# Blockwise four-bit rounding on VectorE: arithmetic on the upper half-word of the quotient in place of seven 32-bit comparisons

## The chip, the cores and the metric

The kernel runs on all 8 cores of one Trainium2 chip. Each core computes a slice of the tokens, with no exchange between cores. The metric is the device time of one launch in microseconds (us), that of the slowest core.

## The reference

A batch of 2 sequences of 2048 tokens with 128 features goes through a chain of layers: a global attention with 16 heads of 8, a quantised gated feed-forward of width 352 (the layer of this change), two windowed attentions with feed-forwards, and six rotary layers. The quantised layer is

```python
def fp4_quant_dequant(x):            # blocks of 16 along the last dim
    scale = max(max(abs(xb)) / 6.0, 1e-12)
    xn = xb / scale
    idx = searchsorted([0.25, 0.75, 1.25, 1.75, 2.5, 3.5, 5.0], abs(xn))
    return [0, 0.5, 1, 1.5, 2, 3, 4, 6][idx] * sign(xn) * scale

x = x + fp4_linear(silu(fp4_linear(n, w_gate)) * fp4_linear(n, w_up), w_down)   # n = layernorm(x)
```

where `fp4_linear` rounds both its operands in this way before the product. So three things are rounded on each core: the weights once (1120 numbers in each of 128 partitions), the normalised tokens (x), and the hidden values after the gate (h).

## The kernel before, in words

The kernel is a sequence of passes, each a block with one hand-written instruction list per engine; engines meet only at semaphores and at the barrier between passes. Four passes matter here.

`split_qkv_pass` opens the kernel. At its end ScalarE takes Abs and Sign of the loaded weights (lines 725 and 726) into `ax` and `sg`, while SyncE waits for the attention operands that are still being loaded (line 807).

`full_attention_pass` is the global attention. After its last row of maxima, VectorE runs `round_weights` (line 1188): the weights are rounded there, before the last attention output (line 1183) is due. GpSimd multiplies the weights' signs by the half scale at line 1040.

`fp4_pass` (line 1321) is the quantised feed-forward. The core's 2048 tokens are worked in `NC` = 4 chunks of 512 (4 tiles of 128), in a software pipeline of six steps `c` = 0 to 5. Step `c` rounds the tokens of chunk `c`, gates and rounds the hidden values of chunk `c-1`, and adds the output of chunk `c-2`. In the row names, `fp_xn` are the normalised tokens, `fp_xq` the rounded ones, `fp_pg` and `fp_pu` the products for gate and up, `fp_gs` the silu, `fp_h` the hidden values, `fp_hq` the rounded ones, `fp_pt` and `fp_hqT` their transposes, `fp_py` the output. On VectorE a step is, in this order:

- `gated` of tiles 0 and 1 of chunk `c-1` (line 1539);
- `normalise` of chunk `c` (line 436), then the rounding of x: `fp4_levels` and line 1556, 512 numbers in each partition;
- the moments of chunk `c+1` (lines 424, 427), while there is one;
- `gated` of tiles 2 and 3 of chunk `c-1`;
- the rounding of h: `fp4_levels` and line 1572, 1408 numbers in each partition;
- the addition of chunk `c-2` to X (line 1578).

On TensorE a step is the gate and up products of tiles 0 and 1 of chunk `c-1` (lines 1408, 1412), the transposes and down products of chunk `c-2` (lines 1387, 1397), the gate and up products of tiles 2 and 3, and the transposes of the rounded tokens (line 1444). On ScalarE it is silu of tiles 0 and 1 (line 1459), Abs and Sign of x (lines 1483, 1484), the copies of the transposed hidden values (lines 1466, 1467), silu of tiles 2 and 3, the square root, Abs and Sign of h (lines 1504, 1505), and the copy of the transposed tokens (line 1508). GpSimd multiplies each sign tile by the half scale (line 1520). SyncE loads the weights of the following passes (`prefetch`) and waits for them at the pass's end.

`fp4_levels` (line 1292) is the rounding itself: the block maximum (1297), scale, half scale and reciprocal (1299 to 1302), the quotient of the absolute value (1305), then seven comparisons with the midpoints, each fused with an addition or a doubling (1308 to 1317). All are on 32-bit floats, with a drain between dependent instructions. The last multiplication with the signed half scale follows in the caller:

```python
nc.vector.tensor_scalar(lev, ab, 5.0, 2.0, ALU.is_gt, ALU.mult)
nc.vector.tensor_scalar(up, ab, 1.75, None, ALU.is_gt)
for mid in (3.5, 2.5):
    dve.drain()
    nc.vector.scalar_tensor_tensor(out=lev, in0=ab, scalar=mid, in1=lev, op0=ALU.is_gt, op1=ALU.add)
```

After the four chunks comes the windowed attention, whose first VectorE work needs X.

Of the kernel before, what the change touches and what calls it, by code (L numbers as in the profile page):

```python
# [606 lines left out]
def split_qkv_pass(nc, R, x, Vc, scratch, stacks, w, const, moves, fp4):  # L607
# [5 lines left out]
    with ExitStack() as ctx:  # L613
# [196 lines left out]
def full_attention_pass(nc, Vc, AO, scratch, stacks, const, fp4):  # L810
# [19 lines left out]
    with ExitStack() as ctx:  # L830
# [158 lines left out]
        def _(pool):  # L989
# [302 lines left out]
def fp4_levels(nc, dve, x, xabs, nb, b, halved, absed):  # L1292


    ab, lev, up = b["ab"][:, 0:nb, :], b["lev"][:, 0:nb, :], b["up"][:, 0:nb, :]
    bm, sc, rc, hs = (b[n][:, 0:nb] for n in ("bm", "sc", "rc", "hs"))
    nc.vector.tensor_reduce(bm, x, AX.X, ALU.max, apply_absolute_value=True)
    dve.drain()
    nc.vector.tensor_scalar(sc, bm, 1.0 / 6.0, 1e-12, ALU.mult, ALU.max)
    dve.drain()  # L1300
    nc.vector.tensor_scalar(hs, sc, 0.5, None, ALU.mult).then_inc(halved, 1)
    nc.vector.reciprocal(rc, sc)
    dve.drain()
# [10 lines left out]
    nc.vector.scalar_tensor_tensor(out=lev, in0=lev, scalar=2.0, in1=up, op0=ALU.mult, op1=ALU.add)
    for mid in (1.25, 0.75, 0.25):
        dve.drain()
        nc.vector.scalar_tensor_tensor(out=lev, in0=ab, scalar=mid, in1=lev, op0=ALU.is_gt, op1=ALU.add)
    dve.drain()


def fp4_pass(nc, R, fp4, const, prefetch=()):
# [5 lines left out]
    with ExitStack() as ctx:  # L1327
        k = Kit(nc, ctx, "fp_")
        wg, wu = k.sb("wg", [P, F0]), k.sb("wu", [P, F0])
        wd = k.sb("wd", [P, 3, D])  # L1330
        buf = {"ab": k.sb("ab", [P, CH * NBH, FB]), "lev": k.sb("lev", [P, CH * NBH, FB]),
               "up": k.sb("up", [P, CH * NBH, FB])}
        for n in ("bm", "sc", "rc", "hs"):
            buf[n] = k.sb(n, [P, CH * NBH])
        sg = k.sb("sg", [P, CH * NBH, FB])
        ax = k.sb("ax", [P, CH * NBH, FB])
        st, mv = k.sb("st", [P, CH, 6]), k.sb("mv", [P, CH, 2])
# [172 lines left out]
        @block.gpsimd  # L1510
        def _(pool):

            def step(c, p):

                for sign, hv, out, t, d, nb in ((signs_x, halved_x, signed_x, sgx, c, CH * NBX),
                                                (signs_h, halved_h, signed_h, sg, c - 1, CH * NBH)):
                    if has(d, NC):
                        pool.wait_ge(sign, upto(d))
                        pool.wait_ge(hv, upto(d))
# [3 lines left out]
            lagged(NC, 2, 2, step)  # L1523

        @block.vector
        def _(dve):
# [15 lines left out]
            def step(c, p):  # L1542
                if c >= 2 and has(c - 1, NC):
                    gated(c - 1, (0, 1))
                if has(c, NC):
                    src = R[:, c * CH:(c + 1) * CH, :]
                    dve.wait_ge(rooted, upto(c))
                    dve.wait_ge(signs_x, upto(c - 1))
                    normalise(nc, dve, xn, src, mv, sd, rs).then_inc(n_in, 1)
                    dve.drain()  # L1550
                    fp4_levels(nc, dve, blocks(xn[:, :, :]), axx[:, :, :], CH * NBX, buf, halved_x,
                               lambda: dve.wait_ge(absed_x, upto(c)))

                    dve.wait_ge(signed_x, upto(c))
                    dve.wait_ge(x_ps, upto(c - 1))
                    nc.vector.tensor_tensor(out=blocks(xq[:, :, :]), in0=buf["lev"][:, 0:CH * NBX, :],
                                            in1=sgx[:, :, :], op=ALU.mult).then_inc(xq_sb, 1)
                if c == 0:
                    tokens_moments(1)
                if has(c - 1, NC):  # L1560
                    if c == 1:
# [4 lines left out]
                    dve.drain()
                    fp4_levels(nc, dve, blocks(h[:, :, :]), ax[:, :, :], CH * NBH, buf, halved_h,
                               lambda: dve.wait_ge(absed_h, upto(c - 1)))

                    dve.wait_ge(signed_h, upto(c - 1))  # L1570
                    dve.wait_ge(t_ps, upto(c - 2, CH))
                    nc.vector.tensor_tensor(out=blocks(hq[:, :, :]), in0=buf["lev"][:, :, :],
                                            in1=sg[:, :, :], op=ALU.mult).then_inc(hq_sb, 1)
                    dve.drain()
# [1086 lines left out]
```

## Time and profile before

| | us |
|---|---|
| median of 3 runs | 1988.56 |
| lowest and highest of them | 1984.68, 2162.33 |
| the profiled execution's own time | 1982.52 |
| its span (slowest core, core 2) | 1980.7 |
| VectorE busy | 1510.7 (76% of the span) |
| TensorE busy | 1676.0 (85%) |
| ScalarE busy | 1395.5 (70%) |

The span runs from the first to the last instruction of the slowest core; the 1.8 us between it and the execution's own time lie around the program. Busy shares are averages over passes with different limits, so the pass that a change touches has to be read by itself.

### The profile page before, as it was taken

To read this page: it belongs to the slowest core of one execution; us is meant where nothing else is said; L and a number is where in the kernel's file an instruction comes from. 1 tells how busy PE (TensorE), PEld (TensorE's weight loads), DVE (VectorE), ACT (ScalarE), POOL (GpSimd) and SP (SyncE) were. 2 spreads that over 40 slices of the span, in tenths; PEclk is the share of its full clock that TensorE was granted. 3 is DMA by queue.
4 is the path that set the end of the run, shared out by engine and by line. 5 is a ranking of instruction groups with operands and counts; after the bars stand their busy time and mean duration, and the time that the engine had idled before them with its cause. 6 is when DMAs were issued, how large, how long until landed. Compare 5 with 4: busy or idle time off the path is not lost. (4 is left out here: it accounts for less than half of the span.)

```text
span 1980.7 us, 49068 instructions; the slowest of 8 cores (1968.4 to 1980.7 us)
## 1 busy us (share of the span) xinstructions
PE 1676.0 (85%) x18781; PEld 948.6 (48%) x18781; DVE 1510.7 (76%) x2793; ACT 1395.5 (70%) x2104; POOL 874.7 (44%) x1323
## 2 busy tenths in 40 slices
PE   4699999999999995435999659955999999999996
PEld 2122222222222223224888547743677677777775
DVE  5699999999999966885555435535899798999893
ACT  2168888888888894323666427753789798999895
POOL 3465555556655520100000220004877676777770
PEclk9579999999999997677999879987999999999998
DMA  3200001000000003100000230001010101010000
GB/s 103 66 2 2 3 2 35 2 2 28 10 2 2 2 2 81 59 0 1 3 3 3 51 66 2 2 20 51 8 37 23 36 13 47 17 43 24 2 3 8
DMA packets 71504, 43.00 MB, mean 22 GB/s; under 512 B 39564, under 2 KB 66640, under 8 KB 70504
## 3 DMA queue, kind: packets, MB, share of 16 engines
q1 hardware_dynamic: 70696, 39.08, 7.7%
q8 instruction: 150, 2.46, 0.5%
q10 hardware_dynamic: 576, 0.79, 0.1%
q14 instruction: 82, 0.67, 0.1%
HBM read 34.17 MB, written 5.57 MB: 20 GB/s over the span
## 5 line engine op out<-in xcount | busy, mean ns | idle before, releaser
L1161 DVE TENSOR_REDUCE fa_mxb<-fa_pM 128x1 f32<-128x512 f32 x896 | 560.4, 680 | 41.4 <-PE fa_pM L1065 29.6
L1140 ACT ACTIVATE fa_pexp<-fa_pS 128x1024 f32<-128x1024 f32 x512 | 495.7, 1025 | 85.7 <-PE fa_pS L1103 80.3
L1065 PE MATMUL fa_pM<-A_kst,A_qst 51*128 51x512 bf16 x896 | 309.5, 402 | 24.4 <-DVE fa_mxb L1161 17.3
L1116 PE MATMUL fa_pO<-fa_pexp,A_vst 128*32 128x512 f32 x2048 | 274.0, 606 | 0.1
L1103 PE MATMUL fa_pS<-A_qst,A_kst 51*128 51x512 bf16 x1024 | 245.6, 384 | 7.8 <-ACT fa_pair L1135 4.0
L2489 POOL TENSOR_TENSOR D_qc<-D_qc,D_qs 128x256 f32<-128x256 f32 x256 | 209.6, 844 | 53.5 <-DVE D_qs L2374 48.6
L1065 PEld LDWEIGHTS fa_pM<-A_kst,A_qst 51*128 51x128 bf16 x896 | 75.6, 94 | 303.1 <-DVE fa_mxb L1161 290.2
L2075 PE MATMUL D_pj<-D_wqk,D_xs 128*128 128x512 f32 x256 | 137.0, 620 | 7.8 <-DVE D_xs L2362 5.9
L2541 POOL TENSOR_TENSOR D_qn<-D_qc,D_rc 128x512 f32<-128x512 f32 x128 | 130.5, 1051 | 6.9 <-issue 6.9
L1015 POOL TENSOR_TENSOR fa_excess<-fa_pair 128x512 f32<-128x512 f32 (+1 forms) x128 | 127.9, 999 | 10.2 <-ACT fa_pair L1135 0.7
L1103 PEld LDWEIGHTS fa_pS<-A_qst,A_kst 51*128 51x128 bf16 x1024 | 56.7, 94 | 131.0 <-ACT fa_pexp L1140 85.8
L2374 DVE TENSOR_TENSOR D_qc<-D_pj,D_rot_q 128x512 f32<-128x512 f32 x128 | 87.6, 684 | 37.1 <-ACT D_sq L2233 25.0
L2255 ACT COPY D_band<-D_pT 32x512 f32<-32x512 f32 x160 | 98.5, 616 | 3.3 <-issue 1.0
L587 POOL TENSOR_TENSOR C_f_x<-C_f_xn,C_g 128x256 f32<-128x256 f32 x8 | 5.8, 727 | 196.1 <-DVE C_f_xn L436 196.1
L2122 PE MATMUL D_pO<-D_band,D_v 128*64 128x128 f32 x1024 | 88.4, 295 | 4.5 <-ACT D_band L2255 2.3
L1001 POOL CAST fa_mpart<-fa_mx 128x4 bf16<-128x4 f32 x64 | 12.4, 194 | 176.4 <-DVE fa_mx L1168 176.4
L2233 ACT ACTIVATE D_sq<-D_pj 128x512 f32<-128x512 f32 x128 | 77.0, 602 | 18.1 <-PE D_pj L2075 17.7
L1135 ACT COPY fa_pair<-fa_pS 128x1024 f32<-128x1024 f32 x64 | 65.2, 1019 | 34.5 <-PE fa_pS L1065 33.3
L1116 PEld LDWEIGHTS fa_pO<-fa_pexp,A_vst 128*32 128x32 f32 x2048 | 40.6, 108 | 98.1 <-issue 73.4
L2082 PEld LDWEIGHTS D_pt<-ident,D_qn 128*128 128x128 f32 x512 | 62.7, 141 | 51.8 <-issue 51.2
L2374 DVE TENSOR_TENSOR D_qs<-D_pj,D_rot_q 128x512 f32<-128x512 f32 x128 | 86.8, 679 | 0.0
L2381 DVE TENSOR_REDUCE D_ss<-D_sq 128x8 f32<-128x512 f32 x128 | 86.2, 674 | 0.0
(309 smaller groups left out, 3657.7 us busy)
## 6 DMA issues: line engine op xcount, KB each, us to landing
D_wqk<-L_ffn_Wqkv SPq DMA_DIRECT2D x6, 1024.0 KB, 6.6
A_qst<-max_rows SPq DMA_DIRECT2D x256, 0.8 KB
D_wv<-L_ffn_Wqkv SPq DMA_DIRECT2D x6, 512.0 KB, 7.1
D_wo<-L_ffn_Wo SPq DMA_DIRECT2D x6, 512.0 KB, 4.0
D_w<-L_ffn_W SPq DMA_DIRECT2D x6, 341.0 KB
q_parts<-sp_parts SPq DMA_DIRECT2D x4, 384.0 KB
k_parts<-sp_parts SPq DMA_DIRECT2D x12, 128.0 KB
A_qst<-q_parts SPq DMA_DIRECT2D x24, 64.0 KB
```

The lines of the kernel that those rows point to most:

```text
L1015: nc.gpsimd.tensor_tensor(out=over, in0=other, in1=one, op=ALU.subtract)
L1065: return nc.tensor.matmul(to, qst[rows, gi % 2, j // 2, q0:q0 + P], kst[rows, gi % 2, j // 2, kb * 512:(kb + 1) * 512], start=True, stop=True)
L1103: last = nc.tensor.matmul(pS[:, 2 * (i % 2) + r, :], kst[rows, par, hp, kt * P:(kt + 1) * P], qst[rows, par, hp, q0:q0 + QC], start=True, ...
L1116: last = nc.tensor.matmul(pO[32 * j:32 * j + 32, :], vst[:, n // NQ % 2, kt, j, :], pe_[:, kt % 2, j, :], start=(kt == 0), stop=(kt == KT ...
L1140: nc.scalar.activation(pe_[:, kt % 2, 2 * hp:2 * hp + 2, :], pS[:, pair_banks(i), :], ACT.Exp, scale=float(HD0) ** -0.5).then_inc(pair_don ...
L1161: nc.vector.tensor_reduce(mxb[:, qt, j, kb:kb + 1], bank(use), AX.X, ALU.max).then_inc(max_sb, 1)
L2075: nc.tensor.matmul(pj[:, c % 2, :], xs[:, t % 2, 0:P], here[t].wqk[:, c * 512:(c + 1) * 512], start=True, stop=True).then_inc(projected, 1)
L2122: nc.tensor.matmul(o, v[:, t % 4, cols], band[:, h, :], start=True, stop=False, skip_group_check=True)
L2255: last = nc.scalar.copy(*band_copy(q, own))
L2374: last = nc.vector.tensor_tensor(out=d[:, c, :].rearrange("p (h d) -> p h d", d=HD), in0=src, in1=table[:, o:o + HD].unsqueeze(1).broadcas ...
L2489: last = nc.gpsimd.tensor_tensor(out=a[:, :, e, :], in0=a[:, :, e, :], in1=b[:, :, 1 - e, :], op=ALU.add)
L2541: nc.gpsimd.tensor_tensor(out=qn[:, c, :].rearrange("p (h d) -> p h d", d=HD), in0=qc[:, c, :].rearrange("p (h d) -> p h d", d=HD), in1=bc ...
```

## The change

The rounding is rewritten as `fp4_round`, which takes the signed value itself and works on codes of 16 bits. The quotient by the half scale is computed in 32 bits (slightly scaled down, so that a value on a midpoint rounds as the reference does). Its upper 16 bits, read as every second half-word of the tile, are masked to drop the sign; what is left is a bfloat16 number cut short. From 2.0 upward, adding 32 to the code and masking its low six bits rounds it to the next level of the grid; below 2.0 two comparisons give the three low levels. Sign and half scale come in two multiplications at the end. ScalarE's Abs and GpSimd's multiplication of sign and half scale are gone, with their semaphores, and the sign tiles are bfloat16. The waits that were on the Abs and on the signed half scale become one wait on the sign.

```diff
+    nc.vector.tensor_reduce(bm, x, AX.X, ALU.max, apply_absolute_value=True)
+    nc.vector.tensor_scalar(hs, bm, 1.0 / 12.0, 0.5e-12, ALU.mult, ALU.max)
+    nc.vector.reciprocal(rc, hs)
+    nc.vector.scalar_tensor_tensor(out=ab, in0=x, scalar=UNDER, in1=bcast(rc, FB), op0=ALU.mult, op1=ALU.mult)
+    nc.vector.tensor_scalar(pc, upper, 0x7FFF, None, ALU.bitwise_and)
+    nc.vector.tensor_scalar(tc, pc, float(0x4000), 32.0, ALU.max, ALU.add)
+    nc.vector.tensor_scalar(uf, pf, 0.5, -2.0, ALU.is_ge, ALU.add)
+    nc.vector.tensor_scalar(vf, pf, 1.5, None, ALU.is_ge)
+    nc.vector.tensor_scalar(tc, tc, 0xFFC0, None, ALU.bitwise_and)
+    nc.vector.tensor_tensor(out=uf, in0=uf, in1=vf, op=ALU.add)
+    nc.vector.tensor_tensor(out=tf, in0=tf, in1=uf, op=ALU.add)
+    signs_ready()
+    nc.vector.tensor_tensor(out=tf, in0=tf, in1=sign, op=ALU.mult)
+    out_free()
+    return nc.vector.tensor_tensor(out=out, in0=tf, in1=bcast(hs, FB), op=ALU.mult)
...
-                    nc.scalar.activation(ax[:, :, :], blocks(h[:, :, :]), ACT.Abs).then_inc(absed_h, 1)
                     nc.scalar.activation(sg[:, :, :], blocks(h[:, :, :]), ACT.Sign).then_inc(signs_h, 1)
...
-                        nc.gpsimd.tensor_tensor(out=t[:, :, :], in0=t[:, :, :], in1=bcast(buf["hs"][:, 0:nb], FB),
-                                                op=ALU.mult).then_inc(out, 1)
```

(The drains between dependent instructions, which stand as before, are left out.) `pc`, `tc`, `uc`, `vc` are uint16 tiles and `pf`, `tf`, `uf`, `vf` the same bytes read as bfloat16.

In order, on VectorE, the rounding of h in step 2 before, from the scale on (`fp_ab` is the quotient, `fp_lev` and `fp_up` the levels being built, `fp_sg` the signed half scale):

```order
L1299 TENSOR_SCALAR fp_sc<-fp_bm 128x88
L1301 TENSOR_SCALAR fp_hs<-fp_sc 128x88
L1302 RECIPROCAL fp_rc<-fp_sc 128x88
L1305 TENSOR_TENSOR fp_ab<-fp_ax,fp_rc 128x1408 [waits sp_ident_in]
L1308 TENSOR_SCALAR fp_lev<-fp_ab 128x1408
L1309 TENSOR_SCALAR fp_up<-fp_ab 128x1408
L1312 SCALAR_TENSOR_TENSOR fp_lev<-fp_ab,fp_lev 128x1408 x2
L1314 SCALAR_TENSOR_TENSOR fp_lev<-fp_lev,fp_up 128x1408
L1317 SCALAR_TENSOR_TENSOR fp_lev<-fp_ab,fp_lev 128x1408 x3
L1572 TENSOR_TENSOR fp_hq<-fp_lev,fp_sg 128x1408 [waits sp_written1,sp_high]
```

And the same place on VectorE now (`fp_p`, `fp_t`, `fp_u`, `fp_v` are the 16-bit tiles):

```order
L1308 TENSOR_SCALAR fp_hs<-fp_bm 128x88
L1310 RECIPROCAL fp_rc<-fp_hs 128x88
L1312 SCALAR_TENSOR_TENSOR fp_ab<-fp_h,fp_rc 128x1408
L1314 TENSOR_SCALAR fp_p<-fp_ab 128x1408
L1317 TENSOR_SCALAR fp_t<-fp_p 128x1408
L1318 TENSOR_SCALAR fp_u<-fp_p 128x1408
L1319 TENSOR_SCALAR fp_v<-fp_p 128x1408
L1321 TENSOR_SCALAR fp_t<-fp_t 128x1408
L1322 TENSOR_TENSOR fp_u<-fp_u,fp_v 128x1408
L1324 TENSOR_TENSOR fp_t<-fp_t,fp_u 128x1408
L1327 TENSOR_TENSOR fp_t<-fp_t,fp_sg 128x1408 [waits sp_momented]
L1330 TENSOR_TENSOR fp_hq<-fp_t,fp_hs 128x1408 [waits sp_split]
```

The wait that stood in front of the quotient (on Abs) has moved to the last multiplication but one (on Sign). Nine instructions on 1408 numbers after the scale's became ten, eight of which take and give 16-bit numbers only. (Semaphore names are those of the first pass that used the semaphore.)

On ScalarE, from the root in step 2 to the first copy of transposed hidden values in step 3, before:

```order
L1452 ACTIVATE fp_sd<-fp_mv,eps 128x4 [waits sp_qkv_in]
L1504 ACTIVATE fp_ax<-fp_h 128x1408 [waits sp_middle,sp_written0]
L1505 ACTIVATE fp_sg<-fp_h 128x1408
L1508 COPY fp_xqT<-fp_pa 128x512 [waits sp_split]
L1459 ACTIVATE fp_gs<-fp_pg 128x352 [waits sp_written0,sp_v_sb] x2
L1483 ACTIVATE fp_axx<-fp_xn 128x512 [waits sp_n_ps,sp_x_in2]
L1484 ACTIVATE fp_sgx<-fp_xn 128x512
L1466 COPY fp_hqT<-fp_pt 128x256 [waits sp_fp4_in,sp_written1]
```

On ScalarE in the same place now:

```order
L1458 ACTIVATE fp_sd<-fp_mv,eps 128x4 [waits sp_x_in3]
L1509 ACTIVATE fp_sg<-fp_h 128x1408 [waits sp_rooted,sp_middle]
L1512 COPY fp_xqT<-fp_pa 128x512 [waits sp_n_sb]
L1465 ACTIVATE fp_gs<-fp_pg 128x352 [waits sp_middle,sp_n_T] x2
L1489 ACTIVATE fp_sgx<-fp_xn 128x512 [waits sp_rest_in,sp_x_in2]
L1472 COPY fp_hqT<-fp_pt 128x256 [waits sp_v_sb,sp_split]
```

One Abs ahead of each Sign is gone; the rest keeps its order, as does everything on TensorE.

## Rows read from the trace of the kernel before

**Rows 1.** Windows, the feed-forward pass: stretch, length, PE, PEld, DVE, ACT, POOL, PEclk, DMA, GB/s

```profile
764.50:919.00 154.50, 62.60 (x233) 42.90 (x233) 131.26 (x184) 44.43 (x88) 14.75 (x8) 0.65 0.17 45
```

**Rows 2.** Groups by line and form, VectorE, same stretch: busy us, mean ns

```profile
L1317 DVE SCALAR_TENSOR_TENSOR fp_lev<-fp_ab,fp_lev 128x1408 f32<-128x1408 f32 x12 | 19.5, 1626 | 0.9
L1305 DVE TENSOR_TENSOR fp_ab<-fp_ax,fp_rc 128x1408 f32<-128x1408 f32 x4 | 13.0, 3254 | 1.8 <-ACT fp_ax L1504 1.6
...
L1317 DVE SCALAR_TENSOR_TENSOR fp_lev<-fp_ab,fp_lev 128x512 f32<-128x512 f32 x12 | 8.3, 693 | 0.9
...
L1309 DVE TENSOR_SCALAR fp_up<-fp_ab 128x1408 f32<-128x1408 f32 x4 | 3.5, 884 | 0.0
...
L1309 DVE TENSOR_SCALAR fp_up<-fp_ab 128x512 f32<-128x512 f32 x4 | 1.7, 420 | 0.0
```

**Rows 3.** Groups by line and form, VectorE, whole span: instructions with 16-bit tiles

```profile
L753 DVE TENSOR_TENSOR sp_parts<-sp_rest,sp_parts 128x1024 bf16<-128x1024 f32 x4 | 4.9, 1225 | 0.3
L751 DVE CAST sp_parts<-sp_rest 128x1024 bf16<-128x1024 f32 x4 | 2.8, 694 | 0.3
```

**Rows 4.** Timeline, VectorE, steps 2 and 3: start, length, instruction

```profile
817.74 0.69 DVE L1297 TENSOR_REDUCE fp_bm<-fp_xn 128x32 f32<-128x512 f32 x1
...
819.27 1.42 DVE L1305 TENSOR_TENSOR fp_ab<-fp_axx,fp_rc 128x512 f32<-128x512 f32 x1
...
826.88 0.87 DVE L424 BATCH_NORM_STATS2 fp_st<-X 128x6 f32<-128x128 f32 x4
...
828.11 0.92 DVE L1539 TENSOR_TENSOR fp_h<-fp_gs,fp_pu 128x352 f32<-128x352 f32 x2
829.12 1.62 DVE L1297 TENSOR_REDUCE fp_bm<-fp_h 128x88 f32<-128x1408 f32 x1
...
831.99 3.86 DVE L1305 TENSOR_TENSOR fp_ab<-fp_ax,fp_rc 128x1408 f32<-128x1408 f32 x1
...
849.68 0.69 DVE L1578 TENSOR_TENSOR X<-X,fp_py 128x512 f32<-128x512 f32 x1
850.28 0.95 DVE L1539 TENSOR_TENSOR fp_h<-fp_gs,fp_pu 128x352 f32<-128x352 f32 x2
...
861.74 0.94 DVE L1539 TENSOR_TENSOR fp_h<-fp_gs,fp_pu 128x352 f32<-128x352 f32 x2
```

**Rows 5.** Timeline, GpSimd, step 2

```profile
831.78 2.58 POOL L1520 TENSOR_TENSOR fp_sg<-fp_sg,fp_hs 128x1408 f32<-128x1408 f32 x1 [11.64 <-ACT fp_sg L1505]
```

**Rows 6.** Timeline, VectorE, step 4 and the last addition

```profile
888.94 1.62 DVE L1297 TENSOR_REDUCE fp_bm<-fp_h 128x88 f32<-128x1408 f32 x1
...
893.31 1.63 DVE L1305 TENSOR_TENSOR fp_ab<-fp_ax,fp_rc 128x1408 f32<-128x1408 f32 x1 [1.57 <-ACT fp_ax L1504]
...
911.00 0.69 DVE L1578 TENSOR_TENSOR X<-X,fp_py 128x512 f32<-128x512 f32 x1
917.64 0.69 DVE L1578 TENSOR_TENSOR X<-X,fp_py 128x512 f32<-128x512 f32 x1 [5.96 <-PE fp_py L1397]
```

**Rows 7.** Timeline, TensorE, steps 2 and 3: the up products of two tiles

```profile
826.52 0.76 PE L1412 MATMUL fp_pu<-fp_wu,fp_xqT 128*128 128x352 f32 x2
...
835.91 1.16 PE L1412 MATMUL fp_pu<-fp_wu,fp_xqT 128*128 128x352 f32 x2
...
861.03 0.76 PE L1412 MATMUL fp_pu<-fp_wu,fp_xqT 128*128 128x352 f32 x2
```

**Rows 8.** Timeline, ScalarE, step 2

```profile
817.68 0.63 ACT L1483 ACTIVATE fp_axx<-fp_xn 128x512 f32<-128x512 f32 x1 [15.43 <-DVE fp_xn L436]
818.21 0.61 ACT L1484 ACTIVATE fp_sgx<-fp_xn 128x512 f32<-128x512 f32 x1
```

**Rows 9.** Timeline, VectorE, the end of the global attention

```profile
752.42 0.26 DVE L1183 RECIPROCAL fa_rs<-fa_pM 128x16 f32<-128x16 f32 x1 [11.99 <-PE fa_pM L1088]
```

**Rows 10.** Waits of SyncE: total us, times, longest

```profile
SPq L1327 <- PEq L1327: 109.3, 1, 109.3
...
SPq L807 <- DMA A_kst<-k_parts: 3.4, 1, 3.4
```

More of the change, by code:

```diff
@@ L9 @@
 BF16 = mybir.dt.bfloat16
+U16 = mybir.dt.uint16
 ACT = mybir.ActivationFunctionType
@@ L724, in _ @@
             act.wait_ge(fp4_in, 16 * len(fp4.moves))
-            nc.scalar.activation(fp4.ax[:, :, :], fp4.ws[:, :, :], ACT.Abs)
             nc.scalar.activation(fp4.sg[:, :, :], fp4.ws[:, :, :], ACT.Sign)
@@ L1038, in _ @@
                     take(gi + 1)
-            pool.wait_ge(halved, 1)
-            nc.gpsimd.tensor_tensor(out=fp4.sg[:, :, :], in0=fp4.sg[:, :, :], in1=bcast(fp4.buf["hs"][:, :], FB),
-                                    op=ALU.mult).then_inc(signed, 1)
         @block.tensor
@@ L1188, in round_weights @@
             def round_weights():
-                fp4_levels(nc, dve, fp4.ws[:, :, :], fp4.ax[:, :, :], fp4.n, fp4.buf, halved, lambda: None)
-                dve.wait_ge(signed, 1)
-                nc.vector.tensor_tensor(out=fp4.ws[:, :, :], in0=fp4.buf["lev"][:, :, :], in1=fp4.sg[:, :, :], op=ALU.mult)
+                fp4_round(nc, dve, fp4.ws[:, :, :], fp4.ws[:, :, :], fp4.sg[:, :, :], fp4.n, fp4.buf,
+                          lambda: None, lambda: None)
             for use in stream:
@@ L1282, in rounding @@
         a, nbx = self.a, D // FB
-        self.sg, self.ax = k.sb("w_sg", [P, self.n, FB]), k.sb("w_ax", [P, self.n, FB])
-        self.buf = {n: k.sb("w_" + n, [P, self.n, FB]) for n in ("ab", "lev", "up")}
-        self.buf.update({n: k.sb("w_" + n, [P, self.n]) for n in ("bm", "sc", "rc", "hs")})
+        self.sg = k.sb("w_sg", [P, self.n, FB], BF16)
+        self.buf = code_buffers(k, "w_", self.n)
         self.moves = [(self.ws[0:m, o + j * nbx:o + (j + 1) * nbx, :].rearrange("p a b -> p (a b)"), src[j * P:j * P + m, :])
@@ L1289, in rounding, with code_buffers @@
         self.moves.append((self.ws[:, 6 * nbx:, :].rearrange("p a b -> p (a b)"), a["L0_ffn_w_down"]))
-def fp4_levels(nc, dve, x, xabs, nb, b, halved, absed):
-    ab, lev, up = b["ab"][:, 0:nb, :], b["lev"][:, 0:nb, :], b["up"][:, 0:nb, :]
-    bm, sc, rc, hs = (b[n][:, 0:nb] for n in ("bm", "sc", "rc", "hs"))
+UNDER = 1.0 - 2.0 ** -24
+CODES = ("p", "t", "u", "v")
+def code_buffers(k, tag, n):
+    buf = {"ab": k.sb(tag + "ab", [P, n, FB])}
+    buf.update({name: k.sb(tag + name, [P, n, FB], U16) for name in CODES})
+    buf.update({name: k.sb(tag + name, [P, n]) for name in ("bm", "hs", "rc")})
+    return buf
@@ L1297, in fp4_levels, with fp4_round @@
+def fp4_round(nc, dve, out, x, sign, nb, b, signs_ready, out_free):
+    ab = b["ab"][:, 0:nb, :]
+    pc, tc, uc, vc = (b[n][:, 0:nb, :] for n in CODES)
+    pf, tf, uf, vf = (ap.bitcast(BF16) for ap in (pc, tc, uc, vc))
+    bm, hs, rc = (b[n][:, 0:nb] for n in ("bm", "hs", "rc"))
+    upper = ab.bitcast(U16).rearrange("p n (f t) -> p n f t", t=2)[:, :, :, 1]
     nc.vector.tensor_reduce(bm, x, AX.X, ALU.max, apply_absolute_value=True)
     dve.drain()
-    nc.vector.tensor_scalar(sc, bm, 1.0 / 6.0, 1e-12, ALU.mult, ALU.max)
+    nc.vector.tensor_scalar(hs, bm, 1.0 / 12.0, 0.5e-12, ALU.mult, ALU.max)
@@ L1310, in fp4_levels @@
-    for mid in (3.5, 2.5):
-        dve.drain()
-        nc.vector.scalar_tensor_tensor(out=lev, in0=ab, scalar=mid, in1=lev, op0=ALU.is_gt, op1=ALU.add)
+    nc.vector.tensor_scalar(pc, upper, 0x7FFF, None, ALU.bitwise_and)
     dve.drain()
[L1314 to L1317, printed above, removed]
+    nc.vector.tensor_scalar(tc, pc, float(0x4000), 32.0, ALU.max, ALU.add)
@@ L1318, in fp4_levels @@
+    nc.vector.tensor_scalar(uf, pf, 0.5, -2.0, ALU.is_ge, ALU.add)
+    nc.vector.tensor_scalar(vf, pf, 1.5, None, ALU.is_ge)
     dve.drain()
+    nc.vector.tensor_scalar(tc, tc, 0xFFC0, None, ALU.bitwise_and)
+    nc.vector.tensor_tensor(out=uf, in0=uf, in1=vf, op=ALU.add)
+    dve.drain()
+    nc.vector.tensor_tensor(out=tf, in0=tf, in1=uf, op=ALU.add)
+    dve.drain()
+    signs_ready()
+    nc.vector.tensor_tensor(out=tf, in0=tf, in1=sign, op=ALU.mult)
+    dve.drain()
+    out_free()
+    return nc.vector.tensor_tensor(out=out, in0=tf, in1=bcast(hs, FB), op=ALU.mult)
@@ L1330, in fp4_pass @@
         wd = k.sb("wd", [P, 3, D])
[L1331 to L1336, printed above, removed]
+        buf = code_buffers(k, "", CH * NBH)
+        sg = k.sb("sg", [P, CH * NBH, FB], BF16)
         st, mv = k.sb("st", [P, CH, 6]), k.sb("mv", [P, CH, 2])
@@ L1350, in fp4_pass @@
         w_ps, w_sb = k.sem("w_ps"), k.sem("w_sb")
-        sgx = k.sb("sgx", [P, CH * NBX, FB])
-        axx = k.sb("axx", [P, CH * NBX, FB])
+        sgx = k.sb("sgx", [P, CH * NBX, FB], BF16)
         n_in = k.sem("n_in")
-        absed_x, absed_h = k.sem("absed_x"), k.sem("absed_h")
         momented, rooted = k.sem("momented"), k.sem("rooted")
-        halved_x, signs_x, signed_x, xq_sb = (k.sem(n) for n in ("halved_x", "signs_x", "signed_x", "xq_sb"))
-        halved_h, signs_h, signed_h, hq_sb = (k.sem(n) for n in ("halved_h", "signs_h", "signed_h", "hq_sb"))
+        signs_x, xq_sb = k.sem("signs_x"), k.sem("xq_sb")
+        signs_h, hq_sb = k.sem("signs_h"), k.sem("hq_sb")
         x_ps, x_T = k.sem("x_ps"), k.sem("x_T")
@@ L1508, in _ @@
                     nc.scalar.copy(xqT[:, c % 2, :], pa[:, :]).then_inc(x_T, 1)
[L1510 to L1519, printed above, removed]
-                        nc.gpsimd.tensor_tensor(out=t[:, :, :], in0=t[:, :, :], in1=bcast(buf["hs"][:, 0:nb], FB),
-                                                op=ALU.mult).then_inc(out, 1)
-            lagged(NC, 2, 2, step)
         @block.vector
@@ L1550, in step @@
                     dve.drain()
[L1551 to L1557, printed above, removed]
+                    fp4_round(nc, dve, blocks(xq[:, :, :]), blocks(xn[:, :, :]), sgx[:, :, :], CH * NBX, buf,
+                              lambda: dve.wait_ge(signs_x, upto(c)),
+                              lambda: dve.wait_ge(x_ps, upto(c - 1))).then_inc(xq_sb, 1)
                 if c == 0:
@@ L1566, in step @@
                     dve.drain()
[L1567 to L1573, printed above, removed]
+                    fp4_round(nc, dve, blocks(hq[:, :, :]), blocks(h[:, :, :]), sg[:, :, :], CH * NBH, buf,
+                              lambda: dve.wait_ge(signs_h, upto(c - 1)),
+                              lambda: dve.wait_ge(t_ps, upto(c - 2, CH))).then_inc(hq_sb, 1)
                     dve.drain()
```

8 lines of the change are left out of this document (removed).

## The prediction

> **What bounds the kernel now.** I read the busy time by stretches first, because the change touches one pass and the shares of the whole span (TensorE ahead) mislead there. In the feed-forward pass VectorE is busy 131.3 of 154.5 us and no other engine reaches half [rows 1]. Then the groups by line: nearly all of that time is the rounding, above all two-source instructions on 1408 numbers at 1.63 us each [rows 2]. Then VectorE's timeline, to see whether it ever waits: from 817.74 to 850.28 its instructions follow one another [rows 4]. So inside this pass, what VectorE gives up comes off the end, until another engine is late. The pass ends with the last addition at 917.64, behind TensorE and ScalarE working off the last rounded hidden values [rows 6]; that tail of 6.6 us stays.
>
> **Rounding of h, before.** It lasts from 829.12 to 849.68, 20.56 us [rows 4]. Its quotient (line 1305) takes 3.86 us there although the same form takes 1.63 us in step 4 [rows 6]: it starts 0.21 us after GpSimd's multiplication of 2.58 us [rows 4, 5], and stands in it. That 2.2 us goes with the GpSimd instruction. In step 4 the rounding lasts 22.06 us, 888.94 to 911.00, since its quotient first waits 1.57 us for Abs [rows 6]; the GpSimd instruction then meets another line. The other two roundings of h I price like the first.
>
> **Rounding of h, after.** The start, maximum to reciprocal, is 831.99 - 829.12 = 2.87 us [rows 4]; one small scaling falls away in it, which I leave out. The new quotient is a two-source 32-bit instruction without company: 1.63, and 0.08 for the drain (two drained ones in a row stand about that far apart; two without a drain overlap by as much), so 1.71. The last multiplication has a 32-bit side: 1.71 again.
>
> Between them stand eight instructions on 16-bit tiles, and the trace has none whose operands are all 16-bit. Two rows have one 16-bit side. A cast from 32 to 16 bits of 1024 numbers takes 0.694 us, a subtraction that writes 16 bits 1.225 us [rows 3]. The 32-bit forms give the lines to compare: one source 0.420 us at 512 and 0.884 at 1408, so 0.52 ns a number and a fixed 0.155; two sources 0.693 and 1.626, so 1.04 ns a number and a fixed 0.16 [rows 2]. At 1024 these give 0.69 and 1.23, as in rows 3: one narrow side brings nothing. For all-narrow operands the dear bound is one number per 1.04 ns (1.63 us at 1408), the 32-bit rows lie at 0.88 and 1.63, and the cheap bound is the fixed part, 0.16. I take the middle between the fixed part and the 32-bit row of the same kind, which is what half the bytes would give if bytes set the rate: 0.52 for one source and 0.89 for two. The first mask is the exception, because it reads every second half-word, so that its reads still span 32 bits a number: 0.88, the one-source row.
>
> The Trainium skill has prices for these ("VectorE: DVE Perf Modes", The perf-mode tier table): on 2048 numbers, tensor_scalar 693 ns in bf16 against 1227 in fp32, tensor_tensor 1224 against 2293. By it the seven instructions on plain 16-bit rows would cost what I took, to 0.03 us, and its rule for packing (Mode 2×_1P) excludes a step of two, which speaks against a quicker first mask; no run here shows either yet.
>
> The sum, start to start: 2.87 + 1.71 + first mask 0.96 + three codes (0.44 + 0.44 + 0.60, two of them with no drain behind) + second mask 0.44 + three two-source instructions at 0.97 + 1.71 = 12.08 us. That saves 8.5 us in each of three roundings, and 10.0 in step 4 (22.06 - 12.08, where the wait for Abs goes too and Sign is ready 8 us before it is needed). Together 35.4 us.
>
> **Rounding of x.** Before: 817.74 to 826.88, 9.14 us. After, with the 512-number rows: start 819.27 - 817.74 = 1.53, quotient 0.77, mask 0.50, codes 0.21 + 0.21 + 0.37, mask 0.21, three at 0.51, and 0.61 for the last, with nothing drained behind it: 5.94. So 3.2 us are freed four times, but they aren't worth the same. In steps 0 and 1 VectorE's work feeds the other engines directly and they follow: 2 x 3.2. In steps 2 and 3 the gating of tiles 2 and 3 comes next, and it needs the up products, which stand behind the transposes and down products of the chunk before. The second product ends at 826.52 + 0.76 = 827.28 [rows 7], when VectorE reaches the gating at 828.11 [rows 4]; freed of 3.2 us it gets there first and waits. The chain moves up only by the missing Abs, 818.21 - 817.68 = 0.53 us [rows 8], because Sign and the copies of transposed hidden values are in one queue behind it. So the product ends at 826.75 and the gating of the last tile (0.05 to start, 0.52 long) at 827.32, against 829.03 before: 1.7 us. In step 3 the same working from 861.79 [rows 7] and 862.68 [rows 4] gives 0.85 us. Together 6.4 + 1.7 + 0.85 = 8.95 us.
>
> **What costs nothing, and its cover.** The gate and up products of tiles 0 and 1 end at 837.07 [rows 7] and are wanted at 850.28 [rows 4]: 13.2 us of cover, of which the shorter rounding of h takes 8.5, so nobody waits there. The prefetch of the later weights ends long before the pass: SyncE waits 109.3 us for the program there [rows 10], and I take 44 of it. Rounding the weights gets about 7 us shorter, but VectorE sits idle for 11.99 us after it until the last attention output comes [rows 9]: nothing, as before. The Abs of the weights at the end of the first pass lies in SyncE's wait for the attention operands of 3.4 us [rows 10]: nothing, at most its own microsecond. One wait is moved: the wait for Sign now holds the last two multiplications and what follows them, but Sign runs right behind the gating, some 8 us ahead.
>
> **The sum.** 35.4 + 8.95 = 44.4 us. From the profiled execution's own time: 1982.52 - 44.4 = 1938.1. That execution lies 6.0 us under the median of the runs shown and 2.2 under their lowest; from the lowest, 1984.68 - 44.4 = 1940.3. I say 1940 us.
>
> **The rivals.**
> 1. *The two masks run one number at a time*, since nothing in the trace is a bitwise operation. They would cost 1.63 at 1408 and 0.69 at 512, that is 1.86 us more in each h and 0.67 in each x of the first two steps: 8.8 us of the gain gone, 1949. For it: no row; against it: the comparison of line 1309 is as fast as any one-source row, so the operation seems not to matter.
> 2. *Narrow operands bring nothing at all*, as in rows 3. One-source 0.88 and two-source 1.63: an h rounding of 15.7 us and an x of 7.2; 4.8 x 3 + 6.3 + 1.9 x 2 + 1.7 + 0.85 = 27 us saved, 1957. The two rows speak for it, but each has a 32-bit side.
> 3. *All 16-bit instructions fall to one number per 1.04 ns*: h 19.4, x 8.6; some 8 us saved, 1976. The change then does what it says and brings next to nothing.
> 4. *Cheaper still*: towards the fixed part the saving has its end at 65 us (h 7.7, x 4.3), 1920; some of the way would also come if TensorE, less long idle between its bursts, got a higher granted clock than the mean 0.65 of this pass [rows 1], which would shorten the chain that x waits for.
> 5. *Slower than before: half-words are read or written at less than one a cycle.* The place is the eight instructions between quotient and last multiplication. They may cost 20.56 - 2.87 - 1.71 - 1.71 = 14.3 us in an h rounding before it is longer than now, 1.79 each; at two cycles of 1.04 ns a number (3.1 us each) an h takes 31 us, and the kernel some 50 us more, 2035. Against it: the cast writes half-words at the full rate of its form [rows 3].
>
> **How the numbers follow.** My forecast has 0.64, with a range of its own of 1934 to 1946; rival 1 has 0.12, rival 2 0.12, rival 3 0.05, rival 4 0.05, rival 5 0.02. The range of 1930 to 1958 holds the forecast, rivals 1 and 2 and the nearer part of rival 4. Faster by over 2%, about what a measurement of this kernel can tell from no change, needs 39.7 us: nine in ten of the forecast (0.57) and rival 4, so 0.62. Rivals 1 to 3 and the rest of the forecast are within 2%: 0.36. Slower has rival 5's 0.02.
>
> **What would show it.** In the profile after, the feed-forward pass should be near 110 us long in place of 154.5, each h rounding near 12 us, the one-source 16-bit instructions on 1408 numbers near 0.52 us and the two-source ones near 0.89, the first mask at 0.88, the quotient at 1.63, and VectorE should wait 1 to 2 us for the up products of tiles 2 and 3 in steps 2 and 3. No other pass should change its length. Two-source rows at 1.63 or masks at 1.63 would show rivals 2 or 1; a VectorE that waits at the gating of tiles 0 and 1 would show that I misjudged the cover.

## The result, and the profile after

The changed kernel takes 1939.18 us (median of five executions, 1933.63 to 2003.69) against 1997.47 for five of the kernel before, the three of "Time and profile before" among them; the ratio of the two is 0.9716, with a 95% interval of 0.9664 to 0.9769. (Executions in which a die ran at a lower granted clock are left out of the ratio, not of the medians.) The profiled execution took 1936.61 us, 45.9 less than the 1982.52 of the one before; its span is 1934.8 on core 4.

The feed-forward pass again as a window, with the columns of [rows 1]: it is 107.96 us long where it was 153.54 (764.79 to 918.33, inside the stretch of [rows 1]), so 45.6 of the 45.9 us lie in it. VectorE's busy time fell from 131.3 to 85.6, the granted clock rose from 0.65 to 0.70.

```profile
763.95:871.91 107.96, 63.02 (x233) 44.80 (x233) 85.62 (x176) 37.22 (x80) 0.00 (x0) 0.70 0.25 65
```

VectorE's groups by line and form in that stretch, to be laid beside [rows 2, 3]:

```profile
L1330 DVE TENSOR_TENSOR fp_hq<-fp_t,fp_hs 128x1408 f32<-128x1408 bf16 x4 | 6.5, 1626 | 0.3
L1312 DVE SCALAR_TENSOR_TENSOR fp_ab<-fp_h,fp_rc 128x1408 f32<-128x1408 f32 x4 | 6.5, 1625 | 0.3
...
L1314 DVE TENSOR_SCALAR fp_p<-fp_ab 128x1408 uint16<-128x1408 uint16 x4 | 3.6, 894 | 0.3
L1324 DVE TENSOR_TENSOR fp_t<-fp_t,fp_u 128x1408 bf16<-128x1408 bf16 x4 | 3.6, 892 | 0.3
...
L1317 DVE TENSOR_SCALAR fp_t<-fp_p 128x1408 uint16<-128x1408 uint16 x4 | 2.1, 527 | 0.3
L1321 DVE TENSOR_SCALAR fp_t<-fp_t 128x1408 uint16<-128x1408 uint16 x4 | 2.1, 526 | 0.3
L1318 DVE TENSOR_SCALAR fp_u<-fp_p 128x1408 bf16<-128x1408 bf16 x4 | 2.1, 520 | 0.0
...
L1317 DVE TENSOR_SCALAR fp_t<-fp_p 128x512 uint16<-128x512 uint16 x4 | 1.2, 294 | 0.3
```

Three speeds stand side by side on the same 1408 numbers. With a 32-bit side and two sources 1.63 us; two 16-bit sources, or one source read at every second half-word (L1314), 0.89; one dense 16-bit source 0.53. The quotient, 3254 ns on the mean before, is at 1625.

VectorE's timeline in step 2, the place of [rows 4], and the gating of tiles 2 and 3 in step 3; a bracket is the idle time ahead and what ended it:

```profile
799.55 0.69 DVE L1306 TENSOR_REDUCE fp_bm<-fp_xn 128x32 f32<-128x512 f32 x1
...
805.35 0.86 DVE L425 BATCH_NORM_STATS2 fp_st<-X 128x6 f32<-128x128 f32 x4
...
807.71 0.52 DVE L1528 TENSOR_TENSOR fp_h<-fp_gs,fp_pu 128x352 f32<-128x352 f32 x1 [1.04 <-PE fp_pu L1418]
808.89 0.52 DVE L1528 TENSOR_TENSOR fp_h<-fp_gs,fp_pu 128x352 f32<-128x352 f32 x1 [0.66 <-PE fp_pu L1418]
809.51 1.62 DVE L1306 TENSOR_REDUCE fp_bm<-fp_h 128x88 f32<-128x1408 f32 x1
...
812.26 1.63 DVE L1312 SCALAR_TENSOR_TENSOR fp_ab<-fp_h,fp_rc 128x1408 f32<-128x1408 f32 x1
...
818.77 0.89 DVE L1327 TENSOR_TENSOR fp_t<-fp_t,fp_sg 128x1408 bf16<-128x1408 bf16 x1
...
821.46 0.69 DVE L1559 TENSOR_TENSOR X<-X,fp_py 128x512 f32<-128x512 f32 x1
822.06 0.95 DVE L1528 TENSOR_TENSOR fp_h<-fp_gs,fp_pu 128x352 f32<-128x352 f32 x2
...
832.31 0.52 DVE L1528 TENSOR_TENSOR fp_h<-fp_gs,fp_pu 128x352 f32<-128x352 f32 x1 [2.05 <-PE fp_pu L1418]
833.49 0.52 DVE L1528 TENSOR_TENSOR fp_h<-fp_gs,fp_pu 128x352 f32<-128x352 f32 x1 [0.66 <-PE fp_pu L1418]
```

The rounding of x lasts 805.35 - 799.55 = 5.80 us (9.14 before), that of h 821.46 - 809.51 = 11.95 (20.56 before). No bracket stands at the multiplication by the sign (L1327), the place to which the wait was moved, and none at the gating of tiles 0 and 1 (822.06). The new waits in these two steps are those for the up products of tiles 2 and 3: 1.70 us in step 2 and 2.71 in step 3.

The end of the pass on VectorE, as [rows 6]:

```profile
851.84 1.62 DVE L1306 TENSOR_REDUCE fp_bm<-fp_h 128x88 f32<-128x1408 f32 x1
...
863.79 0.69 DVE L1559 TENSOR_TENSOR X<-X,fp_py 128x512 f32<-128x512 f32 x1
871.22 0.69 DVE L1559 TENSOR_TENSOR X<-X,fp_py 128x512 f32<-128x512 f32 x1 [6.74 <-PE fp_py L1403]
```

Step 4's rounding is now as long as the others, 11.95 us; the wait behind it grew from 5.96 to 6.74.

Outside the pass, the two covers of [rows 9, 10], VectorE's idle time at the end of the global attention and SyncE's wait:

```profile
751.56 0.26 DVE L1179 RECIPROCAL fa_rs<-fa_pM 128x16 f32<-128x16 f32 x1 [18.61 <-PE fa_pM L1084]
```

```profile
SPq L1339 <- PEq L1339: 69.8, 1, 69.8
```

What rounding the weights gave up became idle time (11.99 to 18.61), and SyncE still waits for the program (109.3 to 69.8): neither was worth anything, neither became a limit.

### The profile page after: what moved, and what is told of

The parts are those of the page before. It is cut to its first block and busy times, and to the rows that moved or that the text cites. A ratio compares the mean times of both kernels' runs of the same rounds, so it can differ in the third digit from the quotient of the medians.

```text
span 1934.8 us, 49007 instructions; the slowest of 8 cores (1920.1 to 1934.8 us)
## 1 busy us (share of the span) xinstructions
PE 1671.5 (86%) x18781; PEld 945.0 (49%) x18781; DVE 1459.2 (75%) x2784; ACT 1387.2 (72%) x2095; POOL 857.5 (44%) x1314
```

## The experiments

The page shows one core; the trace holds all eight. From VectorE's timeline of each core I took the stretch from the first rounding of x to the end of the last addition, called the stretch below: 151.0 us before on the mean of eight cores (150.4 to 151.7), 105.6 after (104.8 to 106.3).

**The same instructions on 32-bit tiles** (`wide`). The code tiles and the sign tiles become 32 bits wide and the constants are shifted up by 16 bits, so that the number of instructions and their order stay.

```diff
-    upper = ab.bitcast(U16).rearrange("p n (f t) -> p n f t", t=2)[:, :, :, 1]
+    upper = ab.bitcast(U32)
-    nc.vector.tensor_scalar(pc, upper, 0x7FFF, None, ALU.bitwise_and)
+    nc.vector.tensor_scalar(pc, upper, 0x7FFF0000, None, ALU.bitwise_and)
```

> The same instructions as the changed kernel in the same order, but on 32-bit tiles: the whole word is masked and the constants are moved up by 16 bits. The theory (half the gain of an h rounding comes from operands that are 16-bit throughout): the four one-source instructions on 1408 numbers at 0.88 us in place of 0.52, the three two-source ones at 1.63 in place of 0.89, the mask of the quotient at 0.88 as it is; an h rounding of 15.6 us in place of 12.0, an x rounding of 7.1 in place of 5.8, 17 us more than the changed kernel, a ratio of about 0.986 to before. Rival (the new sequence is short by its instructions, the width does nothing): the same 12.0 us and 0.977.

Measured: 1958.15 us, ratio to the kernel before 0.9855 (0.9818 to 0.9892). The pass of the profiled core is 126.51 us, the stretch 123.3 on the mean of the cores. Groups by form:

```profile
L1324 DVE TENSOR_TENSOR fp_t<-fp_t,fp_u 128x1408 f32<-128x1408 f32 x4 | 6.5, 1626 | 0.3
...
L1317 DVE TENSOR_SCALAR fp_t<-fp_p 128x1408 uint32<-128x1408 uint32 x4 | 3.6, 894 | 0.3
...
L1314 DVE TENSOR_SCALAR fp_p<-fp_ab 128x1408 uint32<-128x1408 uint32 x4 | 3.6, 894 | 0.3
```

What follows: the width is worth 17.7 us of the stretch. The first mask costs the same in both kernels, 894 ns: it reads half-words, but two apart, and gains nothing. The bitwise operations cost what arithmetic on the same width costs: at 16 bits 526 ns for the second mask (L1321) and 527 for maximum and addition (L1317, rows after), at 32 bits 894 for both lines above.

**The kernel before without GpSimd's multiplication** (`no_product`). GpSimd only passes the semaphore on, so the signs go on without the half scale: this multiplication is left out of the computation.

```diff
-                        nc.gpsimd.tensor_tensor(out=t[:, :, :], in0=t[:, :, :], in1=bcast(buf["hs"][:, 0:nb], FB),
-                                                op=ALU.mult).then_inc(out, 1)
+                        pool.drain().then_inc(out, 1)
```

> The kernel before without GpSimd's multiplication of sign and half scale (left out: the rounded values are not scaled back; the semaphores stay). The theory (that instruction stands in the way of VectorE's next one): the quotient of h at 1.63 us in place of 3.9, that of x at 0.69 in place of 1.42, an h rounding of 18.3 us, 11.7 us less than before, a ratio of 0.994. Rival (the quotient is slow by itself, for its broadcast operand): 20.5 us and a ratio of 1.000.

Measured: 1974.99 us, ratio 0.9942 (0.9922 to 0.9962); the stretch is 140.2. The quotient's group, and the quotient of step 4:

```profile
L1304 DVE TENSOR_TENSOR fp_ab<-fp_ax,fp_rc 128x1408 f32<-128x1408 f32 x4 | 6.5, 1625 | 2.4 <-ACT fp_ax L1503 2.2
```

```profile
883.34 1.62 DVE L1304 TENSOR_TENSOR fp_ab<-fp_ax,fp_rc 128x1408 f32<-128x1408 f32 x1 [2.23 <-ACT fp_ax L1503]
```

What follows: the 2.2 us that the quotient lost in [rows 4] were GpSimd's company. In step 4 the quotient still waits for Abs, now 2.23 us, which keeps that rounding 2 us longer than the others.

**A multiplication on GpSimd put back** (`product_back`), into the changed kernel: on a tile of its own, started by Sign and half scale as before.

```diff
+                        pool.wait_ge(sign, upto(d))
+                        pool.wait_ge(hv, upto(d))
+                        nc.gpsimd.tensor_tensor(out=junk[:, 0:nb, :], in0=junk[:, 0:nb, :], in1=bcast(buf["hs"][:, 0:nb], FB),
+                                                op=ALU.mult).then_inc(done, 1)
```

> The changed kernel with a multiplication put back on GpSimd: in each rounding of x and h GpSimd multiplies a tile of its own, filled with ones, by the half scale (512 and 1408 numbers), started as before by Sign and half scale, and VectorE waits for it ahead of the multiplication by the sign. Nothing reads what GpSimd computes. My theory: VectorE's quotient, the next instruction after the reciprocal, reads two 32-bit tiles while GpSimd runs, and stands as it did before (there 3.86 us in place of 1.63). GpSimd's 2.6 us start about 2.05 us after the start of the rounding, the quotient at 2.75, so some 1.8 us more in each of the four roundings of h (11.95 becomes about 13.8), 0.5 us more in x of steps 0 and 1; the pass is 8 us longer, near 116 us, the time 1944, the ratio to the kernel before 0.980. The rival: the company only hurt since GpSimd's operands lay where VectorE's did, or since the 32-bit sequence was long; then the quotient stays at 1.63, the pass at 108 and the ratio at 0.976.

Measured: the stretch is 114.6 us (114.3 to 115.0), 9.2 over the changed kernel's on the same chip (105.3). The time, 1959.84 and a ratio of 0.9817 (0.9763 to 0.9870), tells nothing, since the changed kernel beside it had 0.9821 (below). VectorE and GpSimd in step 2 and in step 4:

```profile
817.86 3.44 DVE L1314 SCALAR_TENSOR_TENSOR fp_ab<-fp_h,fp_rc 128x1408 f32<-128x1408 f32 x1
...
866.45 0.89 DVE L1316 TENSOR_SCALAR fp_p<-fp_ab 128x1408 uint16<-128x1408 uint16 x1
867.41 2.75 DVE L1319 TENSOR_SCALAR fp_t<-fp_p 128x1408 uint16<-128x1408 uint16 x1
870.09 0.52 DVE L1320 TENSOR_SCALAR fp_u<-fp_p 128x1408 bf16<-128x1408 bf16 x1
```

```profile
817.24 2.58 POOL L1578 TENSOR_TENSOR fp_junk<-fp_junk,fp_hs 128x1408 f32<-128x1408 f32 x1 [10.59 <-ACT fp_sg L1513]
...
866.80 2.98 POOL L1578 TENSOR_TENSOR fp_junk<-fp_junk,fp_hs 128x1408 f32<-128x1408 f32 x1 [19.73 <-ACT fp_sg L1513]
```

The quotient starts 0.62 us after GpSimd and ends 1.48 after GpSimd's end (821.30 against 819.82), about its own length: it stood until GpSimd was done. In step 4 GpSimd starts later, and meets the first mask: GpSimd takes 0.40 longer than in step 2, and the next narrow instruction, which has one source, 2.75 us in place of 0.53. That second case I had not expected; I had put the collision on the quotient in all four roundings. The kernel before had it already, on 32-bit numbers: in its step 4 the first comparison, which has one source, took 3.12 us (the second comparison, of the same form, 0.88 [rows 2]), behind a multiplication on GpSimd that had started 0.40 earlier:

```profile
895.02 3.12 DVE L1308 TENSOR_SCALAR fp_lev<-fp_ab 128x1408 f32<-128x1408 f32 x1
```

```profile
894.62 2.76 POOL L1520 TENSOR_TENSOR fp_sg<-fp_sg,fp_hs 128x1408 f32<-128x1408 f32 x1 [26.60 <-ACT fp_sg L1505]
```

In `product_back` it makes the last rounding 14.2 us where the other three are 13.7. GpSimd's tile shares no data with VectorE's instruction here, so the rival that it needed common operands, or the long 32-bit sequence, falls.

**Two copies of transposed hidden values ahead of Sign** (`copies_first`, and the same kernel again as `copies_2`). In steps 2 and 3 of the changed kernel ScalarE takes the first two copies before it waits for the normalised tokens.

```diff
+                    if has(c - 2, NC):
+                        hidden_T(c - 2, (0, 1))
                     act.wait_ge(n_in, upto(c))
...
-                    hidden_T(c - 2)
+                    hidden_T(c - 2, (2, 3) if now else range(CH))
```

> The changed kernel, with ScalarE's copies of the first two transposed hidden tiles moved ahead of Sign of x in steps 2 and 3. The theory (VectorE's wait at the gating of tiles 2 and 3 is the chain copies, down products, up products, and the copies are late because Sign stands ahead of them and waits for the normalised tokens): the chain moves up by 1.5 to 2 us, the waits at the gating (1.7 us in step 2, 2.7 in step 3) fall to under 0.6 each, 3.3 us less than the changed kernel, a pass of 104.7 us. Rival (the chain is set by TensorE's own length at its low granted clock): waits and pass as in the changed kernel.

> The same kernel as in the run that put two copies of transposed hidden values ahead of Sign, again. My theory: in the trace of every core VectorE reaches the rounding of h in steps 2 and 3 at 10.4 and 9.8 us after its first gating, against 12.3 and 11.9, so some 4 us are gone from each core's pass; step 1 is 3.3 us on some cores and 5.0 on others, as in the changed kernel, because it goes with the granted clock and not with this edit. The time of the slowest core is 2 to 4 us under the changed kernel's. The rival: what the two steps gain is given back inside the pass, so that the pass is as long as the changed kernel's on the mean of the eight cores.

Measured: 1936.24 us, ratio 0.9752 (0.9723 to 0.9781), and on another chip 1948.23, 0.9734 (0.9691 to 0.9777). The gating in steps 2 and 3, first run:

```profile
808.49 0.92 DVE L1529 TENSOR_TENSOR fp_h<-fp_gs,fp_pu 128x352 f32<-128x352 f32 x2
809.50 1.62 DVE L1306 TENSOR_REDUCE fp_bm<-fp_h 128x88 f32<-128x1408 f32 x1
...
831.15 0.52 DVE L1529 TENSOR_TENSOR fp_h<-fp_gs,fp_pu 128x352 f32<-128x352 f32 x1 [0.47 <-PE fp_pu L1418]
```

The waits of 1.70 and 2.71 us at this place are gone but for 0.47: the chain that the shorter rounding of x ran into does go through ScalarE's queue. The stretch is 100.5 us in both runs, 5 less than the changed kernel's; 4.2 of the 5 lie in steps 2 and 3, where some 4 were expected, and nothing is given back inside the pass. The time of the slowest core doesn't show it as clearly, and the 2 to 4 us expected there are not confirmed: the ratio stands at 0.9752 against the changed kernel's 0.9755 on one chip, at 0.9734 against its 0.9821 on the other, with overlapping intervals. So the version is better by 5 us in this pass; by how much in time stays open.

**The changed kernel twice more** (`after_again` beside the first three, `after_3` beside the last two), unaltered.

> The changed kernel once more, beside the kernel before on the same chip, to settle the size. Theory (all of the gain lies in the feed-forward pass, 153.5 to 108.0 us between the two traces): 45.6 us less, a ratio of 0.977 to before, and the pass 108 us long again. Rival (the ratio of 0.972 over five runs, some 56 us, is right and some 10 us come from elsewhere): a ratio of 0.972 or under, and another pass shorter by several us in the traces.

> The changed kernel unaltered, beside the two others on this chip. Theory: ratio to the kernel before 0.973 to 0.978; from the first rounding of x to the last addition 104.8 to 106.3 us on each core, with step 1 at 3.3 us on some cores and 4.8 to 5.0 on the others. The rival, that the 3.3 us of step 1 belong to the profile that was read first, would have 5 us on all eight cores.

Measured: 1936.46 us, ratio 0.9755 (0.9728 to 0.9782); and on the other chip 1963.57, 0.9821 (0.9761 to 0.9882). The first interval holds the expected 0.977 and leaves out the rival's 0.972, and no other part of the program got shorter: on the mean of the cores 767.7 us lie ahead of the stretch and 1056.2 behind it in the kernel before, 767.3 and 1056.1 in the first profile after, 767.8 and 1056.7 in this one. The middle of the ratio on the other chip lies above what I had expected, while its stretch, 105.3 us, is the same. The longer time lies behind the stretch: 1061.0 us on the mean and 1081.0 on core 0, whose granted clock from 872 to 1200 us is 0.86 where that of core 2, with 1050.1 us, is 0.94. What lowers it there was not tested.

These runs answer a question that the first profile raised: why step 1 got shorter by 1.85 us between its first gating and the rounding of h, where I had forecast nothing. In the changed kernel this place takes 3.33 us on four, two and five of the eight cores in its three profiles and 4.75 to 5.02 on the others; before it was never under 4.88. Two cores of one execution, TensorE's up products and the granted clock (PEclk, the third column from the right), first core 0, where it takes 3.33:

```profile
781.43 0.86 PE L1418 MATMUL fp_pu<-fp_wu,fp_xqT 128*128 128x352 f32 x2 [2.65 <-DVE fp_h L1528]
...
782.72 0.76 PE L1418 MATMUL fp_pu<-fp_wu,fp_xqT 128*128 128x352 f32 x2
```

```profile
778.00:784.00 6.00, 3.26 (x13) 1.75 (x11) 5.50 (x20) 1.63 (x4) 0.00 (x0) 1.00 0.56 105
```

and core 3, where it takes 5.02:

```profile
784.32 1.46 PE L1418 MATMUL fp_pu<-fp_wu,fp_xqT 128*128 128x352 f32 x2 [2.09 <-DVE fp_h L1528]
...
786.74 1.31 PE L1418 MATMUL fp_pu<-fp_wu,fp_xqT 128*128 128x352 f32 x2
```

```profile
784.00:790.00 6.00, 4.17 (x10) 2.35 (x10) 4.08 (x13) 3.45 (x5) 0.00 (x0) 0.72 1.01 283
```

On both cores TensorE's earlier products had got quicker (from 1.38 to 0.76 us on core 0, from 1.38 to 0.75 on core 3), and it then stood idle for 2.65 and 2.09 us, the brackets above. On core 0 the whole stretch that follows is at 2.4 GHz (granted 1.00) and two products take 0.76 to 0.86 us; on core 3 the mean is 0.72, so part of it is at 1.2, and they take 1.31 to 1.46. The 1.7 us go with the granted clock. What makes it stay up on one core and not on another was not tested.

## Why the prediction was right, step by step

The forecast was 1940 us, with 44.4 us saved; measured were 1939.18, and 45.9 us between the two profiled executions. That the time came out so close is partly luck: 1940 is the lowest of three executions less the saving, and from their median the same saving gives 1944.2. The saving itself is the better test. The mean of eight cores in the first profile, step by step, with the rounding of h taken to the end of its last instruction:

| stretch | before, us | after, us | saved | forecast |
|---|---|---|---|---|
| x of steps 0 and 1, up to the first gating | 21.45 | 14.74 | 6.71 | 6.4 |
| step 1, from the gating to h | 5.11 | 4.15 | 0.96 | 0 |
| h, step 1 | 20.71 | 11.86 | 8.85 | 8.5 |
| to h of step 2 | 13.90 | 12.51 | 1.39 | 1.7 |
| h, step 2 | 20.50 | 11.86 | 8.64 | 8.5 |
| to h of step 3 | 13.33 | 12.69 | 0.64 | 0.85 |
| h, step 3 | 20.47 | 11.86 | 8.61 | 8.5 |
| to h of step 4 | 5.82 | 5.87 | -0.05 | 0 |
| h, step 4 | 22.12 | 11.86 | 10.26 | 10.0 |
| to the end | 7.59 | 8.19 | -0.60 | 0 |
| sum | 151.0 | 105.6 | 45.4 | 44.4 |

Some rows saved more than forecast, 2.1 us together, and some less, 1.2 us together: that the sum agrees to 1.0 us is in part their cancelling.

*The rounding of h* carried the sum, and its terms held: 12.08 us forecast, 11.95 measured from start to start, out of a quotient of 1.63 (taken 1.63), a first mask of 0.89 (0.88), narrow one-source instructions of 0.52 to 0.53 (0.52) and two-source ones of 0.88 to 0.89 (0.89). The choice between far bounds, half the bytes at half the price, was the right one. (The prediction says that the trace has no instruction whose operands are all 16-bit. It has one, the transposition of 32 numbers at L1176, 201 ns; at that length it prices nothing here, and no sum changes.) The page of the Trainium skill weighed there ("VectorE: DVE Perf Modes", The perf-mode tier table) agrees, now with rows: scaled from 2048 to 1408 with the fixed part of the rows, its figures give an estimate of 0.52 and 0.89. Its packing rule for a step of two agrees as well, with the 894 ns of the first mask.

The runs split the h rounding's 8.6 us. Without GpSimd's company it falls from 20.5 to 18.2 (`no_product`), with the new instructions at 32 bits to 15.5 (`wide`), at 16 bits to 11.86: 2.3, 2.7 and 3.7 us. So three parts of like size add up, and the width alone, which gives the change its name, is the largest but not the half. The middle part is a matter of counting. Both roundings have ten instructions on 1408 numbers ("The change" says nine and ten), but before eight of them have two sources and two have one, and now it is five and five: three instructions at 0.89 us in place of 1.63 make 2.2 of the 2.7 us.

*The rounding of x* in steps 0 and 1 was worth its full length, 6.7 us. In steps 2 and 3 it ran into the up products as forecast: of 3.34 freed each time 1.39 and 0.64 arrived, a little less than the 1.7 and 0.85 of the chain. The chain did start earlier by the missing Abs: on the profiled cores its first down product comes 1.04 us after the start of the rounding of x in both steps, where it was 1.56. But TensorE then took longer from there to the end of the second up product, 8.20 us in place of 7.98 in step 2 (granted clock 0.72, before 0.76) and 7.96 in place of 7.63 in step 3 (0.77, before 0.80). Two groups of step 3, before:

```profile
856.25 1.29 PE L1397 MATMUL fp_py<-fp_wd,fp_hqT 128*128 128x128 f32 x6
857.37 0.49 PE L1387 MATMUL fp_pt<-ident,fp_hq 128*128 128x128 f32 x3
```

and after:

```profile
827.50 1.49 PE L1403 MATMUL fp_py<-fp_wd,fp_hqT 128*128 128x128 f32 x6
828.78 0.67 PE L1393 MATMUL fp_pt<-ident,fp_hq 128*128 128x128 f32 x3
```

So the wait in step 3 is 2.71 us and not the 1 to 2 that the prediction names; by its own sum, 3.2 freed less 0.85, it should have said 2.35. `copies_first` shows that the chain is the one named: with the copies moved, the stretches to h of steps 2 and 3 shrink to 10.55 and 10.48.

*What was missed* is small and of both signs, and goes with TensorE's clock, as in the chain just told. Step 1 gained 0.96 us on the mean, as told above. The tail was taken to stay and grew by 0.60. Its window on the profiled core, and two of TensorE's groups in it:

```profile
863.79:871.91 8.12, 7.39 (x36) 6.76 (x36) 1.37 (x2) 2.13 (x8) 0.00 (x0) 0.61 0.00 0
```

```profile
867.36 1.49 PE L1403 MATMUL fp_py<-fp_wd,fp_hqT 128*128 128x128 f32 x6
868.64 0.85 PE L1393 MATMUL fp_pt<-ident,fp_hq 128*128 128x128 f32 x3
```

Before the change, in the same place:

```profile
911.00:918.33 7.33, 6.60 (x36) 5.84 (x36) 1.37 (x2) 2.13 (x8) 0.00 (x0) 0.71 0.00 0
```

```profile
914.57 1.15 PE L1397 MATMUL fp_py<-fp_wd,fp_hqT 128*128 128x128 f32 x6
915.55 0.49 PE L1387 MATMUL fp_pt<-ident,fp_hq 128*128 128x128 f32 x3
```

The clock rises later in the tail than it did. Why, was not tested; TensorE had been idle ahead of the tail for 7.25 us, before for 17.96. I had named a higher granted clock only as a gain (rival 4).

*The rivals.* Rival 1 falls with the masks at 0.89 and 0.53 us; rivals 2, 3 and 5 with the narrow rows at 0.53 and 0.89, and so does the cheap bound of rival 4. Its other half, a higher granted clock, came for the pass as a whole (0.70 in place of 0.65) but not in the chain that x waits for. `wide` is rival 2 made real: it saves 27.7 us of the stretch (151.0 to 123.3), and that rival was worked out at 27. The covers held, as the rows of SyncE and of VectorE's idle time show.

## What to carry to other kernels

Where VectorE bounds a stretch, keeping an elementwise sequence on dense 16-bit tiles brings one-source instructions to 0.6 and two-source ones to 0.55 of their 32-bit time here, for masks, maximum, comparison, addition and multiplication alike; one 32-bit or strided operand in an instruction kept it at the old price, so put the conversion into one instruction. Look first for an instruction on GpSimd beside it: taking that away was a quarter of the gain, and putting it back cost 9 us. Then ask what the freed time runs into; here ScalarE's order of two copies and a Sign decided whether two of the four shorter roundings of x counted.

## What was not expected of the hardware

A GpSimd multiplication of two tiles stops not only VectorE's two-source instructions (3.44 us in place of 1.63) but also a one-source instruction that starts behind it (2.75 in place of 0.53 on 16-bit numbers, and in the kernel before 3.12 in place of 0.88 on 32-bit ones), and takes longer itself behind one that started ahead (2.98 in place of 2.58). The Trainium skill ("SBUF — State Buffer", Who interferes with whom) has VectorE and GpSimd share a pair of ports that the first to start holds for its whole instruction; these rows agree with that. In the first case the instruction ends later than GpSimd's by 1.48 us, close to its own 1.63, though it had started 1.96 us before that end.

The other is the spread between cores of one execution: the same stretch of step 1 takes 3.33 us on some and up to 5.02 on others, with TensorE's granted clock at 1.00 and 0.72.
